# 32-token attentions with four-head score tiles, and cross-attention weights loaded in the feed-forward ahead of it

## The diff under test

In the small attentions a score tile has 64 partitions and four heads, and 128 columns instead of 64, so there are half as many score matmuls. The keys stand four times in SBUF, each copy masked to one head of four: ScalarE takes the keys out of PSUM with their bias once and then makes four masked copies of each of the two feature tiles, in both L0 attentions and in L1. The value rows, transposes and weighing of one tile follow each other on TensorE, VectorE may start on the scores after two tiles instead of four, ScalarE takes half of the values out (L0), the value bias is folded into the output bias (L0), odd heads are merged by predicated copies, and the shift of the layer norm moves to GpSimd. The tables of the L0 attentions are loaded with the first layer's weights.

The cross attention's weights are loaded during the first feed-forward, and its key weights are split into two parts there. The second context is rounded after the first pass's queries instead of before them. In the loop over batches the Exp writes back to PSUM, VectorE scales from PSUM to SBUF, and the score banks are free after the scaling instead of after the Exp.

```diff
+def layer_norm_shift_pool(nc, pool, c, s, buf):
+
+    pool.wait_ge(s["rs"], c + 1)
+    nc.gpsimd.tensor_tensor(buf["mr"][:, :], buf["mv"][:, :, 0], buf["rs"][:, :], ALU.mult).then_inc(s["mr"], 1)
+    pool.wait_ge(s["mr"], c + 1)
+    nc.gpsimd.tensor_tensor(buf["nb"][:, :], s["g"]["zero"][:, :], buf["mr"][:, :], ALU.subtract).then_inc(s["nb"], 1)
...
+    QUAD = 4 * HD
+    R2 = P // QUAD
...
-            for kind in "qk":
+            for kind in ("qk" if over_heads else "qkv"):
...
-            for kind in "vo":
+            for kind in ("vo" if over_heads else "o"):
...
+            ly.s_fold, ly.s_bo = sem(f"{ly.tag}_bv_projected"), sem(f"{ly.tag}_bo_ready")
+        tables = {"halves": sb("halves", [P, 2]), "quarters": sb("quarters", [P, 4]), "odd": sb("odd", [P, 1], U32)}
+        if any(ly.causal for ly in layers):
+            tables["causal"] = sb("causal", [P, 4 * L])
+            tables.update(partner=sb("partner", [P, P]), cos=sb("cos", [P, L]), sin=sb("sin", [P, L]))
+        layers[0].loads += [(t[:, :], dram[k]) for k, t in tables.items()]
+        layers[0].all_loaded = 16 * len(layers[0].loads)
...
+                def fold(ly):
+
+                    pe.wait_ge(ly.s_w, ly.all_loaded)
+                    for k in range(KT):
+                        mm = nc.tensor.matmul(half_bank(TPC - 1), ly.w["bv"][:, k:k + 1].to_broadcast([P, P]),
+                                              ly.w["o"][:, k, :], start=(k == 0), stop=(k == KT - 1))
+                    mm.then_inc(ly.s_fold, 1)
...
+                def weigh_values(b, t):
+
+                    if t % 2 == 0:
+                        pe.wait_ge(s_v[t // 2], b.n + 1)
+                    pe.wait_ge(s_pt, b.n * TPC + t + 1)
...
+                def scores(c, n):
+                    pe.wait_ge(s_q, c.n * KT + KT)
+                    pe.wait_ge(s_km, (c.n + 1) * 4 * KT)
                     for t in range(TPC):
...
-                def scores(c, n):
-                    pe.wait_ge(s_v, c.n * TPC + TPC)
-                    if n is not None:
-                        pe.wait_ge(s_xte, n.n * KT + KT)
-                    pe.wait_ge(s_q, c.n * KT + KT)
-                    pe.wait_ge(s_km, c.n * 2 * KT + 2 * KT)
+                        if t % 2 == 0:
+                            pe.wait_ge(s_v[t // 2], c.n + 1)
+                            if n is not None:
+                                pe.wait_ge(s_xte, n.n * KT + t // 2 + 1)
                         for k in range(KT):
                             for r in range(BPT):
-                                for j in range(R4):
-                                    toks, feats = t * P + r * L, slice(j * PAIR, j * PAIR + PAIR)
+                                for j in range(R2):
+                                    toks, feats = t * P + r * L, slice(j * QUAD, j * QUAD + QUAD)
                                     mm = nc.tensor.matmul(
-                                        pS[r * L:r * L + L, j, t * P + k * 2 * L:t * P + (k + 1) * 2 * L],
+                                        pS[r * L:r * L + L, t // 2 * 2 + j, (t % 2) * D + k * P:(t % 2) * D + (k + 1) * P],
                                         QT[feats, k, toks:toks + L], KM[feats, :, k, toks:toks + L],
                                         start=True, stop=True)
                         mm.then_inc(s_s, 1)
...
+                    if n is not None and c.ly.rope:
+                        pe.wait_ge(s_qs, c.x * KT + KT)
+                    after = [ly for ly in layers if ly.first > 0 and c is not None and ly.first == c.n + 2]
+                    for ly in after:
+                        fold(ly)
+                    for t in range(TPC):
+                        if t == TPC // 2:
+                            for ly in after:
+                                pe.wait_ge(ly.s_bo, 1)
+                        if c is not None:
+                            rows(half_bank(t), source(c), c.ly.w["v"], t, s_vp)
+                        if n is not None:
+                            turn(n, t)
+                        if b is not None:
+                            if t == 0:
+                                banks_free(b, c)
+                            weigh_values(b, t)
                     if c is not None:
                         scores(c, n)
                     if b is not None:
-                        pe.wait_ge(s_ot, (b.n + 1) * BPT * KT)
-                        rows(pR, 2, OT, b.ly.w["o"], s_y)
-
-                turn(Pass(layers[0], 0), None)
+                        pe.wait_ge(s_ot, (b.n + 1) * BPT)
+                        for t in range(TPC):
+                            rows(out_bank(t), OT, b.ly.w["o"], t, s_y)
+
+                for t in range(TPC):
+                    turn(Pass(layers[0], 0), t)
+                if not over_heads:
+                    fold(layers[0])
+                    pe.wait_ge(layers[0].s_bo, 1)
...
                 def values_out(c):
 
                     wait(dve, s_pv, (c.n - 1) * TPC)
-                    for t in range(TPC):
-                        if t % 2 == 0:
-                            dve.wait_ge(s_vp, c.n * TPC + t + 2)
-                        nc.vector.tensor_tensor(V[c.n % 2][:, t, :], half_bank(pS, 0, t), c.ly.w["bv"][:, :],
-                                                ALU.add).then_inc(s_v, 1)
+                    if over_heads:
+                        for i in range(2):
+                            dve.wait_ge(s_vp, c.n * TPC + 2 * i + 2)
+                            nc.vector.tensor_tensor(V[c.n % 2][:, 2 * i:2 * i + 2, :],
+                                                    pS[:, 2 * i, :].rearrange("p (t d) -> p t d", d=D),
+                                                    c.ly.w["bv"][:, :].unsqueeze(1).to_broadcast([P, 2, D]), ALU.add
+                                                    ).then_inc(s_v[i], 1)
+                    else:
+                        dve.wait_ge(s_vp, c.n * TPC + TPC)
+                        nc.vector.tensor_copy(V[c.n % 2][:, 2:4, :].rearrange("p t d -> p (t d)"), pS[:, 2, :]
+                                              ).then_inc(s_v[1], 1)
+
+                def fold_bias(ly):
+                    dve.wait_ge(ly.s_fold, 1)
+                    nc.vector.tensor_tensor(ly.w["bo"][:, :], half_bank(TPC - 1), ly.w["bo"][:, :], ALU.add
+                                            ).then_inc(ly.s_bo, 1)
...
-                        for k in range(KT):
-                            nc.vector.scalar_tensor_tensor(out=own[:, k], in0=odd[:, k], scalar=g["halves"][:, 1:2],
-                                                           in1=own[:, k], op0=ALU.mult, op1=ALU.add).then_inc(s_ot, 1)
+                        nc.vector.copy_predicated(own, tables["odd"][:, :].unsqueeze(2).unsqueeze(3).to_broadcast(
+                            [P, KT, TPC, L]), odd).then_inc(s_ot, 1)
...
                 def scores_out(c, tiles):
 
                     wait(dve, s_pt, c.n * TPC)
-                    dve.wait_ge(s_s, c.n * TPC + TPC)
                     for t in tiles:
-                        dst = S[:, t, :, :].rearrange("p (k j e) s -> p k j (e s)", k=KT, e=2)
+                        dve.wait_ge(s_s, c.n * TPC + t // 2 * 2 + 2)
+                        dst = S[:, t, :, :].rearrange("p (k j e) s -> p k j (e s)", k=KT, e=4)
                         if c.ly.causal:
-                            mask = g["causal"][:, :].unsqueeze(1).unsqueeze(1).to_broadcast([P, KT, R4, 2 * L])
-                            nc.vector.tensor_tensor(dst, tile_cols(pS, t), mask, ALU.add).then_inc(s_m, 1)
+                            mask = tables["causal"][:, :].unsqueeze(1).unsqueeze(1).to_broadcast([P, KT, R2, 4 * L])
+                            nc.vector.tensor_tensor(dst, tile_cols(t), mask, ALU.add).then_inc(s_m, 1)
                         else:
-                            nc.vector.tensor_copy(dst, tile_cols(pS, t)).then_inc(s_m, 1)
+                            nc.vector.tensor_copy(dst, tile_cols(t)).then_inc(s_m, 1)
...
-                    if n is not None:
-                        layer_norm_shift(nc, dve, n.n, s, ln)
                     if b is not None:
                         sums(b, (2, 3))
+                    if c is not None:
+                        c.starts_layer(lambda: dve.wait_ge(c.ly.s_w, c.ly.all_loaded))
                     if c is not None and c.ly.rope:
                         cos_keys(c)
-                        sin_products(c, pS, 2, QS, s_qr, s_qs)
+                        sin_products(c, pS, 1, 2, QS, s_qr, s_qs)
                     if b is not None:
                         turn_probs(b, (0, 1))
                     if c is not None and c.ly.rope:
-                        sin_products(c, pR, 0, KS, s_kr, s_ks)
+                        sin_products(c, pR, 0, 1, KS, s_kr, s_ks)
                         rotated_keys(c)
                     if c is not None:
-                        c.starts_layer(lambda: dve.wait_ge(c.ly.s_w, c.ly.all_loaded))
```

(162 more changed lines are left out.)

146 lines of the change are left out of this document (53 added, 93 removed).

## What the kernel has to compute

```python
# each step is x = x + f(layernorm(x)); h = 16 heads
# L0 xattn: causal attention of 32 tokens to the first 32 context rows, head size 16
# L0 attn : causal self attention of 32 tokens, rotary embedding, head size 16
q, k = q * cos + rotate_half(q) * sin, k * cos + rotate_half(k) * sin
att = softmax(where(causal, q @ k.T / sqrt(16), -inf)) @ v      # per batch and head
y = att @ Wp.T + bp
# L0 ffn  : each token goes to one of 32 experts, hidden size 64
# L1 xattn: 16 heads of 64, keys and values are all 257 context rows
attn = softmax(q @ k.T / sqrt(64), over keys); y = (attn @ v) @ Wo.T + bo
# L1 attn : 32 tokens, no causal mask, softmax over the HEADS axis
# L1 ffn  : 2 of 8 experts per token, hidden size 1024
```

## Baseline

| | |
|---|---|
| time, median of 3 | 1969.39 us (1963.25 to 1969.78) |
| the profiled execution, its span | 1963.34 us, 1961.6 us |
| TensorE busy (matmul) | 1629.3 us, 83% |
| TensorE weight loads | 1195.6 us, 61% |
| VectorE busy | 940.4 us, 48% |
| ScalarE busy | 713.1 us, 36% |
| GpSimd busy | 608.0 us, 31% |

### Profiler output for the unedited kernel

How to read it: one execution, slowest core, us unless ns; L and a number is a source line. 1 busy time by engine, 2 the same in 40 slices (tenths; PEclk the granted TensorE clock), 3 DMA queues, 4 the chain that set the end, 5 groups by cost and what they waited for, 6 DMA issues and landing times. The chain is left out here.

```text
span 1961.6 us, 39082 instructions
## 1 busy us (share of the span) xinstructions
PE 1629.3 (83%) x13714; PEld 1195.6 (61%) x13715; DVE 940.4 (48%) x2638; ACT 713.1 (36%) x1607; POOL 608.0 (31%) x584
## 2 busy tenths in 40 slices
PE   6788743797489999999999999776507999999997
PEld 4555533464387878788787878454404555566554
DVE  3577644222376757667575766267311222222222
ACT  4243311222365656566665656332101111111111
POOL 3355422233142515243342513244260111111111
PEclk9798865555699999999999999887558999999999
DMA  4000032554420313121121311100893111111111
GB/s 134 14 3 3 3 89 75 176 173 147 131 81 28 95 32 88 38 69 54 54 72 35 89 32 55 28 3 2 264 401 109 24 22 22 22 22 24 22 22 14
DMA packets 120211, 135.72 MB, mean 69 GB/s; under 512 B 18500, under 2 KB 113476, under 8 KB 118052
## 3 DMA queue, kind: packets, MB, share of 16 engines
q1 hardware_dynamic: 108884, 115.50, 19.5%
q0 software_dynamic: 10176, 17.65, 3.9%
q10 hardware_dynamic: 1040, 1.05, 0.2%
HBM read 102.92 MB, written 31.24 MB: 68 GB/s over the span
## 5 line engine op out<-in xcount | busy, mean ns | idle before, releaser
L1194 PE MATMUL L1x_pS<-L1x_ctx_t_parts,L1x_queries_to_context 128*128 128x258 f32 x1536 | 209.9, 287 | 1.0 <-DVE L1x_queries_to_context L1372 1.0
L1194 PE MATMUL L1x_pM<-L1x_qt_parts,L1x_ctx_parts 128*128 128x512 f32 x768 | 196.9, 405 | 11.6 <-DVE L1x_qt_parts L1421 10.0
L1544 POOL TENSOR_TENSOR L1x_ctx_t_parts<-L1x_ctx_t,L1x_ctx_t_parts 128x514 fp32r<-128x514 f32 x64 | 83.3, 1301 | 395.1 <-ACT L1x_ctx_t_parts L1497 395.0
L1194 PEld LDWEIGHTS L1x_pS<-L1x_ctx_t_parts,L1x_queries_to_context 128*128 128x128 f32 x1536 | 196.7, 191 | 5.7 <-issue 1.2
L1976 POOL DMA_INDIRECT out<-L1fe_y,L1fe_rows x39 | 60.7, 1558 | 423.3 <-DVE L1fe_y L2024 412.5
L1194 PEld LDWEIGHTS L1x_pM<-L1x_qt_parts,L1x_ctx_parts 128*128 128x128 f32 x768 | 140.7, 189 | 51.9 <-DVE L1x_qt_parts L1421 15.4
L1958 ACT ACTIVATE all_x<-L1fe_pG 128x512 f32<-128x512 f32 x78 | 46.6, 597 | 333.3 <-PE L1fe_pG L1906 333.3
L1511 ACT ACTIVATE L1x_probs<-L1x_pS,L1x_neg_max 128x257 f32<-128x257 f32 x256 | 121.5, 475 | 105.3 <-DVE L1x_neg_max L1414 101.4
L1929 PE MATMUL L1fe_pY<-L1f_w_experts,all_x 128*128 x624 | 144.9, 385 | 9.3 <-ACT all_x L1966 9.2
L1906 PE MATMUL L1fe_pG<-L1f_w_experts,all_x 128*128 x312 | 148.6, 599 | 1.2 <-DVE all_x L1986 1.2
L1906 PE MATMUL L1fe_pU<-L1f_w_experts,all_x 128*128 x312 | 147.4, 595 | 0.0
(11 more groups left out here) (242 smaller groups left out, 3040.7 us busy)
## 6 DMA issues: line engine op xcount, KB each, us to landing
L1x_ctx_t<-in_ctxT SPq DMA_DIRECT2D x64, 257.0 KB, 2.7
L1x_ctx<-in_ctx SPq DMA_DIRECT2D x64, 256.0 KB, 2.7
L1f_w_experts<-in_ffn_gu SPq DMA_DIRECT2D x8, 2048.0 KB
L0fe_w_expert<-in_ffn_w SPq DMA_DIRECT2D x47, 192.5 KB, 2.4
L1x_ctx_last_rows<-in_ctx_last SPq DMA_DIRECT2D x64, 128.0 KB, 3.1
L1f_w_experts<-in_ffn_d SPq DMA_DIRECT2D x8, 1024.0 KB
x_slots<-L0fr_zeros SPq DMA_DIRECT2D x1, 6039.5 KB, 24.7
L0fe_xs<-x_slots SPq DMA_DIRECT2D x47, 128.5 KB, 2.5
```

Source lines behind the costliest of these rows:

```text
L1194: mm = nc.tensor.matmul(out, lhs(x), rhs(y), start=(first and n == 0), stop=(last and n == len(PARTS) - 1))
L1544: nc.gpsimd.tensor_tensor(CTr[:, i, 1, :, 0:SK], CT[:, :, :], CTr[:, i, 0, :, 0:SK].bitcast(F32), ALU.subtract).then_inc(s_ctl, 1)
```

## On the chip

The edit saved 3.3% of the run time.

The kernel after takes 1902.40 us, median of 4 runs (1899.42 to 1905.62), beside 1966.32 us (1962.01 to 1969.78) of the kernel before in the same comparison: a ratio of 0.967, 95% interval 0.9646 to 0.9695.

The account below looks back on a forecast made before the run. TensorE, chained with other engines, was taken to pace the small attentions, and weight transfers the start of the cross attention; 24 - 3 + 21 - 3 = 39 us saved gave 1930 us, range 1900 to 1956.

Parts of the forecast that it names:

- scores of a pass, estimated at 5 us: Small attentions, rotary pass: half as many score matmuls with twice the columns take about 5 us instead of 7.47.
- each matmul costs as now: Small attentions, low bound for the scores: half as many matmuls at today's price each, 3.7 us in a pass.
- twice the columns cost twice the time: Small attentions, high bound for the scores: halving the matmuls while doubling their columns saves nothing, 7.5 us in a pass.
- 2 us for a pass, 24 us in all: Small attentions: shorter scores, VectorE starting after two tiles and shorter head merging save 2 us in each of 12 passes.
- The added key masks take up ScalarE's slack and push the scores back by about 1 us: Rotary pass: 8 masks of 0.665 us instead of 4 add 2.7 us, filling 2.72 us slack; copies behind delay scores.
- The longer list of first loads gives back about 3 us: First loads: their longer list costs about 3 us of the attentions' 24 us gain.
- About 21 us at the start of the cross attention: Cross attention start: 12.3 us of context transfer delay, ScalarE's second context work and 4.68 us key weight wait go.
- The 3 us that the moved split was to cost the feed-forward: First feed-forward: splitting the cross attention's key weights there gives back about 3 us.
- The loop over 64 batches stays even: Cross attention loop: scaling, 416 ns from SBUF, should cost about the same from PSUM, so no net change.
- the rival by which a score bank held longer costs 1 us in each of 64 batches: Cross attention loop: TensorE waits for scaling; with half the attention's gain lost, about 2006 us; chance of slower 0.05.
- 24 less 3: Small attentions: 24 us gained over 12 passes, less about 3 us for the longer list of first loads.
- 21 less 3: Cross attention's side: about 21 us gained at its start, less about 3 us for the split moved into the feed-forward.

## Review

### Why the prediction was right, and which of its terms were mis-sized

The forecast was 1930 us, from 1900 to 1956, faster. Measured were 1902.40 us beside 1966.32 us, ratio 0.967 (0.9646 to 0.9695): the direction held, and the time lies at the lower edge of the range. The gain is 64 us, not 39. That the time is not below the range is partly luck: the loop of the cross attention lost 6.7 us through the place of its code, which has nothing to do with the forecast, and with that loss taken away the kernel took 1899.70 us, just below it.

- **Main cause: half as many score instructions, and TensorE was waiting for instructions.** In the kernel before, TensorE went through 128 score matmuls and their weight loads in 2 us and then waited 1.2 to 2.5 us for the next 16 KB of code; these waits were 28.1 us in the L0 attentions, and 13.6 us in the L1 attention. The four-head tiles leave 5.8 and 2.1 us. The matmuls themselves got shorter too, from about 3.9 us for 256 to 2.07 us for 128. The tiles put alone into the kernel before took it from 1967.73 to 1932.78 us; issuing the scores of the finished kernel twice, with everything else kept, took it from 1902.40 to 1942.27 us, with the waits back every 127 or 128 matmuls.
- **The term that was mis-sized: scores of a pass, estimated at 5 us, took 3.1 us on average.** The estimate lay between "each matmul costs as now" and "twice the columns cost twice the time". The added columns cost next to nothing: 128 matmuls with 128 columns took 2.07 us in a rotary pass, 128 with 64 columns 1.96 us before. And the breaks inside the old 7.47 us were read as part of each matmul's price, though they were labelled as waits for issue and stood 128 matmuls apart; they went away with the instructions. In 12 passes the scores fell by 47.8 us (from 84.9 to 37.1), where 2 us for a pass, 24 us in all, had been forecast for the whole pass. The attentions gained 46.1 us in all, their later start already taken off.
- **The added key masks take up ScalarE's slack and push the scores back by about 1 us: right in the rotary pass that was read.** From the end of the rotary partner matmuls to the first score it was 8.96 us before and is 9.93 us now, and what ends the wait there is ScalarE, whose eight masks take 5.01 us.
- **The longer list of first loads gives back about 3 us: wrong cause.** The first scores do start 25.7 us after the first matmul, not 20.9, but hardly because of the loads: the first projection begins 6.9 us after the first matmul, where it began 6.4 us after it. Most of the rest is a wait of 3.7 us ahead of the scores for ScalarE's copy of the next rows, which stands behind the masks; the forecast had put no such wait in the first pass.
- **A gain the forecast did not have: TensorE's clock.** It fell to 1.2 GHz in every rotary pass before, behind the breaks, and stays at 2.4 GHz in them now; the 16 matmuls of the output projection take 3.72 us instead of 4.7 to 5.9. Either half of the attention's change was enough for that: it stayed up in the rotary passes with the tiles alone, and with the scores issued twice although the breaks came back. It is not the main cause: with the scores issued twice and the clock up the L0 attentions still took 258.9 us, beside 263.4 before and 230.0 after. What the clock alone is worth was not measured; one execution of the unchanged kernel had a mean clock of 0.897, as high as that of the kernel after (0.895), and took 1922.81 us, but no trace shows in which stage.
- **About 21 us at the start of the cross attention: right.** From the last step of the feed-forward to the first matmul with the key weights it was 37.3 us and is 17.1 us. The 3 us that the moved split was to cost the feed-forward came to about 1: from the last matmul of the L0 attentions to its last step it took 219.1 us before and 220.3 us after, its expert stage 124.8 and 125.1 us.
- **The loop over 64 batches stays even: right for its own edit, wrong in the sum.** With the cross attention's part of the change alone the loop took 709.4 us against 709.3. The scaling did get dearer, 480 ns from PSUM against 416, but TensorE's waits for it did not grow: 18.5 us in the loop before, for the probabilities, and 14.9 us with that part alone, 12.2 of them for score banks. So the rival by which a score bank held longer costs 1 us in each of 64 batches came to a fifth of its size and was paid for elsewhere, and putting the Exp back to SBUF in the finished kernel did not make it faster (1906.97 us beside 1902.40). Yet the finished kernel's loop took 716.0 us: the new code of the attentions on ScalarE had moved ScalarE's loop to where its code was fetched again in pass after pass. Moving only ScalarE's code, by 66 instructions, brought the loop back to 709.6 us; the kernel took 1899.70 us.

In the traces the attentions thus gained 46.1 us, where 24 less 3 had been forecast, and the cross attention's side 13.5 us (20.2 less 6.7), where 21 less 3 had been forecast.

Of the attentions' 46.1 us the tiles alone give 29.6, all the rest without fewer score matmuls gives 7.0, and 9.5 come only with both together. What stays open is how the 7.0 and the 9.5 divide between the new order, VectorE's earlier start, its relief and the clock.

### What to carry to other kernels

Where small matmuls come in hundreds, count instructions before columns: here a wait for issue that returned every 128 matmuls with their weight loads was TensorE waiting for its code, and a shape that does the same work in half the instructions took away both matmuls and waits. Read such breaks apart from the price of a matmul when you size a change. And when a loop gets slower without an edit to it, look at the instruction queues of all engines: code elsewhere may have moved the loop.

### What the runs showed of the hardware

- Twice the columns cost next to no more time in these small tiles: 15.3 ns for each matmul of a 32x32 tile with 64 columns (128 in 1.96 us), 16.2 ns for each of a 64x32 tile with 128 columns (128 in 2.07 us), weight loads running alongside.
- In the score stretches of the kernel before, instructions came to TensorE in packets of 16,384 bytes about 3.5 us apart; TensorE was through with 256 instructions in 2 us and waited 1.2 to 2.5 us, until 2.3 to 2.6 us behind a packet. Queue q14 brought packets of 8,192 bytes, 36 from 500 to 1180 us, and 11 once ScalarE's code alone was moved, so it carries ScalarE's code. The place of ScalarE's loop decided whether it was fetched again: five packets in each of the middle passes of the cross attention and about 1.2 us for a pass, gone with a shift of 66 instructions. The Trainium skill (Runtime: NRT & Kernel Launch, section "Instruction fetch mechanics") says that a taken branch whose target is not at hand forces a fetch before execution goes on, and the wait of 1.88 us at the turn of the loop agrees.
- VectorE's scaling of 256 columns took a median of 480 ns from PSUM (473 to 486), and of 257 columns from SBUF 354 ns (342 to 1356): slower, but without the slow single ones. The Trainium skill (VectorE: DVE Perf Modes, section "Why PSUM operands drop a tier") has fp32 from PSUM at the lowest rate, and these rows agree.
